# The second attention of a two-layer program: scores in four row groups, and a new order of TensorE's work per batch

### What is the reference?

```python
# second attention: q is the normed x, k and v come from the 77 rows of ctx; 16 heads of 8 features
qh, kh, vh = split_heads(q @ Wq.T + bq), split_heads(k @ Wk.T + bk), split_heads(v @ Wv.T + bv)
scores = einsum('bhsd,bhtd->bhst', qh, kh) / sqrt(8)
scores = where(mask, scores, -1e9)
out = einsum('bhst,bhtd->bhsd', softmax(scores), vh)
x = x + concat_heads(out) @ W0.T + b0
```

### Which lines change?

The 128 feature rows are split into four row groups of 32, four heads each. The key block of a batch becomes 308 columns wide: row group k holds the keys of its own four heads, zero outside each head's 8 features. Each group's product (32 rows, 308 columns) goes to a PSUM bank of its own, banks 0 to 3, and the masks are put into all four banks first. All 16 key blocks have room in SBUF; nine are built early and seven after the first mixture. The copies of queries and values go: TensorE reads them in place, and the loops are unrolled. VectorE takes the maxima of all four banks in one instruction and subtracts in two. TensorE's round is now scores of b, head transpose of b-3, values of b-2, projection of b-3, transposes of b-1; the last transposes share bank 7 with the head transpose and the projection, and ScalarE does the large weight copies ahead of the exponential and the last copy behind it. Layer norm transposes for the router use bank 3, and the choice of experts of the third group runs in earlier rounds.

```diff
+HG = NH // 4
+CG = HG * SC
+GH_SLOTS = -(-4 * N // CG)
...
-        kblk, gh, act_hi, sil, u1 = room([("kblk", [P, 4, CA + CB])],
+        kblk, gh, act_hi, sil, u1 = room([("kblk", [P, B, CG])],
...
-        bank = [ctx.enter_context(nc.psum_tensor(f"bank{i}", [P, 512], F32)) for i in range(8)]
+        s_banks = ctx.enter_context(nc.psum_tensor("bank", [P, 4, 512], F32))
+        bank = [s_banks[:, i, :] for i in range(4)] + \
+               [ctx.enter_context(nc.psum_tensor(f"bank{i}", [P, 512], F32)) for i in range(4, 8)]
+        s_heads = s_banks[:, :, 0:CG].rearrange("p g (h s) -> p g h s", s=SC)
...
-            def key_block(b, slot):
-
-                for lo, n_s, off in ((0, SA, 0), (SA, SB, CA)):
-                    pool.tensor_tensor(
-                        kblk[:, slot, off:off + NH * n_s].rearrange("p (h s) -> p h s", h=NH),
-                        k1T[:, ds(b, 1), lo:lo + n_s].broadcast_to([P, NH, n_s]),
-                        head_of[:].unsqueeze(2).broadcast_to([P, NH, n_s]), ALU.mult).then_inc(kb_done, 1)
+            def key_block(b):
+
+                pool.tensor_tensor(kblk[:, slot_of_batch(b), :].rearrange("p (h s) -> p h s", h=HG),
+                                   k1T[:, b:b + 1, :].broadcast_to([P, HG, SC]),
+                                   sel4[:, 2, :].unsqueeze(2).broadcast_to([P, HG, SC]), ALU.mult).then_inc(kb_done, 1)
...
+            pool.wait_ge(k1_done, 3)
+            pool.wait_ge(c_sel4, 3)
+            pool.wait_ge(c_split, 1)
+            for b in range(B - GH_SLOTS):
+                key_block(b)
...
-            def queries(b, j):
-
-                since(pool, s1_ps, b * 3, -3)
-                pool.tensor_copy(qt[:, j % 2, :], wideT[:, ds(b * P, P)]).then_inc(qt_done, 1)
-
-            def values(b, j):
-
-                since(pool, o1_ps, b, -1)
-                pool.tensor_copy(vt[:, j % 2, :, :].rearrange("p k n -> p (k n)"),
-                                 v1[:, ds(b, 1), :, :].rearrange("p o k n -> p (o k n)")).then_inc(vt_done, 1)
-
...
+            for b in range(B - GH_SLOTS, B):
+                key_block(b)
+                if b == B - GH_SLOTS:
+                    ln_scale(LN_C + 2, 2)
+                    add_bias(G - 1)
+                    decoded_scale(G - 1)
+            ln_scale(LN_C + G - 1, G - 1)
+            pool.wait_ge(dn_done, G * TPG)
+            pool.wait_ge(dg_done, G)
+            pool.memset(gsp[:], 0.0).then_inc(c_misc, 1)
+            for g in range(G):
+                ln_scale(LN_D + g, 0, 0)
...
-            def scores1(b, j, between):
-                hide = hide1[:, ds(b, 1), :]
-                for bk, lo, n_s, nh, o in ((0, 0, SA, NH // 2, 0), (1, 0, SA, NH // 2, CA // 2), (2, SA, SB, NH, CA)):
-                    since(pe, s1_shifted, b * 3, bk - 2)
-                    mm(bank[bk][:, 0:nh * n_s], ident_h[:], hide[:, :, lo:lo + n_s].broadcast_to([P, nh, n_s]),
-                       start=True, stop=False, skip_group_check=True)
-                    if bk == 0:
-                        pe.wait_ge(qt_done, b + 1)
-                        pe.wait_ge(kb_done, b * 2 + 2)
-                    mm(bank[bk][:, 0:nh * n_s], qt[:, j % 2, :], kblk[:, j % 4, o:o + nh * n_s],
-                       start=False, stop=True, skip_group_check=True).then_inc(s1_ps, 1)
-                    if bk == 0:
-                        between()
+            def scores1(b):
+                hide = hide1[:, b:b + 1, :].broadcast_to([P, HG, SC])
+                since(pe, s1_shifted, 2 * b, 0)
+                for k in range(4):
+                    if k == 3 and b >= 8 and b % 4 == 0:
+                        pe.wait_ge(xnT_done, LN_D + b // 4 - 1)
+                    mm(bank[k][:, 0:CG], ident_h[:], hide, start=True, stop=False, skip_group_check=True)
+                pe.wait_ge(q1_done, b // TPG + 1)
+                pe.wait_ge(kb_done, b + 1)
+                for k in range(4):
+                    rows = slice(32 * k, 32 * (k + 1))
+                    last = mm(bank[k][:, 0:CG], wideT[rows, b * P:(b + 1) * P], kblk[rows, slot_of_batch(b), :],
+                              start=False, stop=True, skip_group_check=True)
+                last.then_inc(s1_ps, 1)
 
             def weights_T(b, j):
                 pe.wait_ge(e1_done, b + 1)
-                pe.wait_ge(pTa_done, b)
+                since(pe, pTa_done, b, 0)
                 for c in range(NA):
-                    last = tr(bank[3 + c // 4][:, P * (c % 4):P * (c % 4 + 1)], e1[:, j % 2, P * c:P * (c + 1)], ident[:])
+                    last = tr(bank[4 + c // 4][:, P * (c % 4):P * (c % 4 + 1)], e1[:, j % 2, P * c:P * (c + 1)], ident[:])
                 last.then_inc(pTa_ps, 1)
-                pe.wait_ge(pTb_done, b)
+
+            def last_weights_T(b, j):
+                since(pe, pTb_done, b, 0)
+                since(pe, x3_done, b, -1)
                 for c in range(2):
-                    last = tr(bank[5][0:RB, P * c:P * (c + 1)], e1[:, j % 2, CA + RB * c:CA + RB * (c + 1)], ident[:])
+                    last = tr(bank[7][0:RB, P * c:P * (c + 1)], e1[:, j % 2, CA + RB * c:CA + RB * (c + 1)], ident[:])
                 last.then_inc(pTb_ps, 1)
 
             def values1(b, j):
-                pe.wait_ge(at1_done, b)
-                pe.wait_ge(vt_done, b + 1)
+                since(pe, at1_done, b, 0)
                 pe.wait_ge(pTb_done, b + 1)
                 for c in range(2):
                     mm(bank[6][:, E * DV * c:E * DV * (c + 1)], pTb[:, j % 2, P * c:P * (c + 1)],
-                       vt[0:RB, j % 2, 1, E * DV * c:E * DV * (c + 1)], start=(c == 0), stop=False, skip_group_check=True)
+                       v1[0:RB, b, 1, E * DV * c:E * DV * (c + 1)], start=(c == 0), stop=False, skip_group_check=True)
                 pe.wait_ge(pTa_done, b + 1)
                 for c in range(NA):
                     last = mm(bank[6][:, 2 * DV * c:2 * DV * (c + 1)], pTa[:, j % 2, P * c:P * (c + 1)],
-                              vt[:, j % 2, 0, 2 * DV * c:2 * DV * (c + 1)], start=False, stop=True, skip_group_check=True)
+                              v1[:, b, 0, 2 * DV * c:2 * DV * (c + 1)], start=False, stop=True, skip_group_check=True)
                 last.then_inc(o1_ps, 1)
 
             def heads_T(b, j):
                 pe.wait_ge(at1_done, b + 1)
-                pe.wait_ge(x3_done, b)
+                since(pe, x3_done, b, 0)
+                pe.wait_ge(pTb_done, min(b + 2, B))
                 tr(bank[7][:, 0:P], at1[:, j % 2, :, :].rearrange("p h d -> p (h d)"), ident[:]).then_inc(at1T_ps, 1)
 
             def project1(b):
...
                    skip_group_check=True).then_inc(y1_ps, 1)
 
             def logits1(g, bk=6, o=LG1):
+                if g == 0:
+                    pe.wait_ge(ld_f1, 16 * N_F1)
                 pe.wait_ge(xnT_done, g + (LN_D + 1))
                 for t in range(TPG):
                     last = mm(bank[bk][:, o + t * E:o + (t + 1) * E], xnT[:, P * t:P * (t + 1)], wr[:],
...
-            def attention1(b, j, first, logits_before=None, before_weights=lambda: None):
-
-                turn = lambda: heads_T(b - 3, j - 3) if first >= 3 else None
-                if first < B:
-                    scores1(b, j, turn)
-                else:
-                    turn()
-                if first >= 3:
+            def attention1(b, queries_mm=lambda: None, logits=None):
+                j = b % 4
+                if b < B:
+                    scores1(b)
+                queries_mm()
+                if logits is not None:
+                    pe.wait_ge(at1_done, b - 2)
+                    logits1(logits)
+                if b >= 3:
+                    heads_T(b - 3, j - 3)
+                if logits is not None:
+                    pe.wait_ge(lg_done, G + logits + 1)
+                if 2 <= b < B + 2:
+                    values1(b - 2, j - 2)
+                if b >= 3:
                     project1(b - 3)
-                if logits_before is not None:
-                    pe.wait_ge(lg_done, logits_before)
-                if 2 <= first < B + 2:
-                    values1(b - 2, j - 2)
-                before_weights()
-                if 1 <= first < B + 1:
+                if 1 <= b < B + 1:
                     weights_T(b - 1, j - 1)
-
-            for b in range(4):
-                if b == 3:
-                    pe.wait_ge(ld_f1, 16 * N_F1)
-                    pe.wait_ge(dc_done, G)
-                    q1(G - 1, 7, 7)
-                    pe.wait_ge(q1_done, G)
-                attention1(b, b, b)
-            with pe.Fori(1, G) as i:
-                def router_T():
-
-                    pe.wait_ge(x3_done, i * 4 + 1)
-                    ln_transpose(i + (LN_D - 1))
-
-                for j in range(4):
-                    attention1(i * 4 + j, j, 4, i + (G - 1) if j == 0 else None,
-                               router_T if j == 3 else lambda: None)
-                pe.wait_ge(at1_done, i * 4 + 2)
```

(219 more changed lines are left out.)

31 lines of the change are left out of this document (4 added, 27 removed).

### Where does the old version spend its time?

One profiled execution on the slowest core, in us unless ns is written; L12 is line 12 of the kernel. 1 busy time (PEld: TensorE's weight loads), 2 busy tenths in 40 slices (PEclk: granted clock), 3 DMA queues, 4 the chain that ended last, 5 costly groups with the idle time before them and its releaser, 6 DMA issues.

```text
span 443.6 us, 6291 instructions
## 1 busy us (share of the span) xinstructions
PE 386.4 (87%) x1843; PEld 261.7 (59%) x1843; DVE 316.5 (71%) x779; ACT 180.7 (41%) x307; POOL 155.0 (35%) x173
## 2 busy tenths in 40 slices
PE   2879778888999967579998998999887999999995
PEld 2557463453344423264777686687755777777773
DVE  3879982268777766973887777677499877767763
ACT  1324313644535424141443333244445555545552
POOL 1582410000002147551326415201043555555553
PEclk9967695999999969875998988899879999999998
DMA  7683000000000000000000000000000000000000
GB/s 186 141 209 84 0 2 0 1 1 0 0 2 0 1 1 2 0 0 1 0 2 0 0 0 0 0 0 0 1 1 1 0 3 24 0 24 0 0 24 24
DMA packets 18441, 8.17 MB, mean 18 GB/s; under 512 B 6719, under 2 KB 18419, under 8 KB 18419
## 3 DMA queue, kind: packets, MB, share of 16 engines
q1 hardware_dynamic: 17899, 7.67, 7.1%
q10 hardware_dynamic: 520, 0.24, 0.2%
HBM read 6.86 MB, written 1.05 MB: 18 GB/s over the span
## 4 chain that ended last, share of the span: by engine, by line
PE 45%; DVE 12%; issue 11%; ACT 4%; POOL 1%; DVEq 0%; ACTq 0%; POOLq 0%
PE bank L923 10%; PE bank L1002 5%; PE bank L871 5%; PE bank L896 4%; PE bank L880 3%; PE bank L778 3%; DVE mx L1648 3%; PE bank L762 2%; ACT room_a L1203 1%; PE bank L866 1%; PE bank L794 1%; PE bank L785 1%; DVE xn L1332 1%; PE bank L842 1%; PE bank L943 1%
## 5 line engine op out<-in xcount | busy, mean ns | idle before, releaser
L580 POOL TENSOR_TENSOR act_lo<-act,act_hi 128x512 fp32r<-128x512 f32 x48 | 62.2, 1297 | 52.0 <-ACT act_hi L1249 52.0
L1750 DVE TENSOR_TENSOR act<-bank,u 128x512 f32<-128x512 f32 (+1 forms) x64 | 44.2, 690 | 6.2 <-DVE u L1743 4.7
L871 PE MATMUL bank<-kblk,qt 128*128 128x512 f32 (+1 forms) x96 | 45.3, 567 | 0.0
L1743 DVE TENSOR_TENSOR u<-bank,sil 128x512 f32<-128x512 f32 x48 | 33.1, 689 | 16.7 <-PE bank L923 14.0
L1244 ACT ACTIVATE sil<-bank 128x512 f32<-128x512 f32 x48 | 28.6, 597 | 39.6 <-PE bank L923 39.3
L1215 ACT ACTIVATE room_c<-room_c 128x1232 f32<-128x1232 f32 x16 | 19.7, 1232 | 59.4 <-DVE room_c L1660 59.4
L1641 DVE TENSOR_REDUCE mxa<-bank 128x8 f32<-128x512 f32 x32 | 21.9, 690 | 29.5 <-PE bank L871 29.4
L438 POOL TENSOR_TENSOR rstd<-mom,half 128x4 f32<-128x4 f32 x16 | 16.2, 1012 | 72.2 <-DVE mom L1313 72.2
L499 POOL TENSOR_TENSOR kblk<-k1T,head_of 128x1024 f32<-128x1024 f32 (+1 forms) x32 | 38.7, 1231 | 4.9 <-PE bank L778 4.9
L923 PE MATMUL bank<-wide_hi,w_hi 128*128 (+1 forms) x96 | 39.1, 407 | 0.8 <-DVE u L1743 0.8
L923 PE MATMUL bank<-wide_lo,w_hi 128*128 (+1 forms) x96 | 38.7, 403 | 0.0
(11 more groups left out here) (216 smaller groups left out, 847.3 us busy)
## 6 DMA issues: line engine op xcount, KB each, us to landing
f_w<-in_L_ffn_W SPq DMA_DIRECT2D x3, 768.0 KB, 10.0
x<-in_x SPq DMA_DIRECT2D x4, 256.0 KB, 4.7
out<-x SPq DMA_DIRECT2D x4, 256.0 KB, 2.3
we<-in_L_ffn_We SPq DMA_DIRECT2D x3, 256.0 KB
room_a<-in_ctx SPq DMA_DIRECT2D x1, 616.0 KB
room_c<-in_mask_BxSxS_fk SPq DMA_DIRECT2D x1, 616.0 KB, 6.7
mask<-in_mask_Bx1xSxS_bf SPq DMA_DIRECT2D x1, 154.0 KB, 4.5
enc_w<-in_L_ffn_enc_W SPq DMA_DIRECT2D x1, 128.0 KB
```

Of the source, the lines that this page charges most:

```text
L580: pool.tensor_tensor(act_lo[:, j % 4, :], act[:, j % 2, :], act_hi[:, j % 4, :].bitcast(F32), ALU.subtract).then_inc(act_lo_done, 1)
L871: mm(bank[bk][:, 0:nh * n_s], qt[:, j % 2, :], kblk[:, j % 4, o:o + nh * n_s], start=False, stop=True, skip_group_check=True).then_inc(s1_ ...
L1743: v.tensor_tensor(u1[:, j % 2, :], bank[2 + j % 2][:], sil[:, j % 2, :], ALU.mult).then_inc(u1_done, 1)
L1750: v.tensor_tensor(act[rows, j % 2, :], bank[bk][rows, :], u1[rows, j % 2, :], ALU.mult).then_inc(act_done, 1)
```

### How fast was the old version?

| | before |
|---|---|
| time, median of 3 runs | 446.96 us (444.24 to 447.62) |
| the profiled execution's own time | 445.33 us |
| its span in the profile | 443.6 us |
| busy in the whole span: PE, DVE, ACT, POOL | 386.4, 316.5, 180.7, 155.0 us |
| first and last score product (L871) start | 175.2 and 301.7 us |
| 206 to 345 us: PE, DVE, ACT, POOL busy | 128.57, 105.79, 54.71, 44.13 of 139.00 us |
| the small maximum (L1648), its run at 262.68 us, with GpSimd idle | 0.17 us |
| granted TensorE clock in 206 to 345 us, share of full speed | 0.90 |

### What happened to the run time?

Change in run time: +1.7%.

| | median, us | range, us | ratio to the kernel before |
|---|---|---|---|
| kernel before | 447.29 | 444.24 to 447.62 | 1 |
| changed kernel | 455.25 | 452.71 to 460.20 | 1.0174 (95%: 1.0098 to 1.0249) |
| changed kernel, timed again on another chip | 454.88 | 452.72 to 455.13 | 1.0219 (95%: 1.0152 to 1.0286) |

A forecast was written before the change was run, and what follows sets the result against it. TensorE was taken to bound the kernel where the change acts, with some stops for VectorE and the router. Rounds falling from 8.4 to 7.5 us save 13.5 us over 15 rounds: 433 us forecast, range 420 to 446.

The forecast's parts named there:

- TensorE bounds the stage, 8.4 us a round on average: Second attention's score-product stage: TensorE holds it, with stops for VectorE and the router; 15 rounds of 8.4 us on average.
- Up to 2.6 us of score products a round go: TensorE's score products: six instructions, 3.5 us a round; four row groups side by side need a quarter, saving up to 2.6.
- Contention leaves the stage: VectorE's small maximum took 0.864 us, against 0.17 with GpSimd idle; most GpSimd key blocks and all its copies leave the stage.
- The loop through ScalarE takes 7.1 us: Head transpose waits for the previous round's last weight copy: 3.48 us products, 2.79 ScalarE work, 0.8 head transpose and hand-offs.
- Router rounds add 1.5 us every fourth: In the stage, every fourth round takes about 1.5 us more for the router, making 7.5 us a round on average.
- The parts ahead and behind were left as they are: The kernel before and after the stage of score products: no change in time was forecast there.
- The rival: TensorE idles in ScalarE's loop, clock falls, row groups run serially, rounds reach 8.8 us: 453 us; slower by over 1%: 0.12.

### Why was the prediction wrong?

The changed kernel takes 455.25 us where 433 (420 to 446) was forecast. **The main cause is the new order of ScalarE's queue.** It put the exponential behind the two large copies and ahead of the small weight copy that the next head transpose waits for, and ahead of the router's copy too. With the exponential alone moved ahead of the two large copies the kernel took 444.11 us instead of 454.88, as long as the kernel before (445.76 on that chip). As it was, the stage became 3.3 us shorter instead of 13.5, and the losses ahead of it (4.2 us) and behind it (8.0 us) made the kernel slower than before.

The ten last rounds of the stage show where the time went (from the sixth to the sixteenth batch's score products; six plain rounds, and four of the two routers):

| kernel | ten rounds, us | six plain | four of the routers | TensorE busy | TensorE idle | granted clock |
|---|---|---|---|---|---|---|
| before | 79.96 | 42.7 | 37.2 | 75.73 | 4.23 | 0.91 |
| changed | 84.94 | 40.5 | 44.4 | 77.23 | 7.71 | 0.75 |
| changed, exponential moved | 74.58 | 38.4 | 36.2 | 71.81 | 2.77 | 0.79 |
| changed, score products over 128 rows | 80.94 | 39.9 | 41.0 | 75.99 | 4.95 | 0.92 |

The moved exponential gave back 10.4 us here, 8.2 of them in the router rounds. About half is idle time of TensorE that went; the other half is the same work done in less busy time. A plain round at full clock fell from 6.58 to 5.33 us, but most are not at full clock: TensorE's busy time in the ten rounds rose by the change, from 75.73 to 77.23 us, though at full clock its work in a plain round fell from 6.60 to 5.43 us. How the cost of the low clock divides between the waits and the narrow products was not told apart. Also not tried: a bank of its own for the last weight transposes, which now share one with the head transpose and so make it wait for the small copy.

- **TensorE bounds the stage, 8.4 us a round on average: right as a reading, wrong as the yardstick.** The 8.4 us mix plain rounds, 6.6 us at the best and all of it TensorE work at full clock, with router rounds of 11.0 and 11.8 us and early rounds of up to 13.1. They also count the last batch's score products in: from first product to first product it is 8.3 us.
- **Up to 2.6 us of score products a round go: the mechanism was right, the size was not.** The row groups run side by side: eight score instructions take 0.80 us, and 2.24 us with all 128 rows, both at full clock. That is 1.44 us. The forecast counted six instructions of 0.59 us one after the other, 3.5 us; but the two instructions of a product overlap, and one product of the three is narrower. The three took 1.02, 1.02 and 0.53 us at full clock. The Trainium skill, "TensorEngine Tiling (Array Packing)", section "Theoretical Speedup", gives up to 4x for a dimension of 32 or less; this case shows 2.24 / 0.80 = 2.8x, with the start and the end of the group in it.
- **Contention leaves the stage: right, but it was not gone.** GpSimd's busy time in 100 us of the stage fell from 35.08 to 3.02 us. Nine key blocks moved to a place where VectorE splits the biases, and there a cast of 96x128 took 721 ns instead of 222.
- **The loop through ScalarE takes 7.1 us: near.** Its parts were right (copies 0.589, exponential 1.243, weight copy 0.375 us); the 0.8 us allowed for hand-offs was too much, and it measured 6.60 us at full clock. The six plain rounds take 6.75 us on average, less than forecast.
- **Router rounds add 1.5 us every fourth, so that a round takes 7.5 us on average: this is the step in the stage that failed.** The two rounds of a router take 22.6 and 21.8 us, 8 us more than two loops of 7.1. They took 17.6 and 19.7 before, 4.4 and 6.5 us more than two rounds of 6.6, so the trace of before did not support 1.5 us either, and the gain was reckoned against an average that held all of it. What the runs showed in its place is the same queue and the clock: with the exponential moved the two rounds take 18.4 and 17.9 us. In the first router round TensorE waits 1.17 us for the small weight copy and 1.25 us for the router's copy; the 16 products behind the first wait take 3.17 us at a granted clock of 0.56, and 1.91 us at full clock with the exponential moved. The sum also left TensorE's clock as it was; in these ten rounds it fell from 0.91 to 0.75.
- **The parts ahead and behind were left as they are: wrong by 12.2 us, the other half of the error.** Ahead, the key blocks slow VectorE: from the first bias cast to the last value product it is 16.0 us instead of 12.9, and 12.9 again with the key blocks built later. Behind, the third group's router work now ends after the last score product, and from there to the first gated product it is 30.9 us instead of 22.9, with 8.3 us of idle TensorE instead of 3.6 and a granted clock of 0.81 instead of 0.86. Two waits of 1.82 and 0.84 us there were taken away by another order of the gate weights, which made a new one of 1.44 us; the stretch became 2 us shorter and the time did not measurably change (ratio 1.0215, beside 1.0219). What makes up the rest of it stays open.
- **The rival, idle TensorE in the loop, a falling clock, row groups one after another, rounds of 8.8 us and 453 us in all: right in two of its three steps, and near in its time partly by luck.** TensorE did idle in the loop, and the granted clock fell from 0.92 to 0.74 between 206 and 306 us. The row groups did not run one after another, rounds averaged 8.2 us, and over half of the error lies outside the stage. Score products over all 128 rows bring the clock back to 0.93 and the time, in spite of the added work, to 451.80 us; so the falling clock was a cause of its own, beside the queue.

With the three orders put back and the narrow products kept, the kernel took 438.15 us beside 441.84 for the kernel before on that chip. So the row groups, with the copies and contention that went with them, are worth 1 to 2%, without an interval, and the orders that came with them cost more than that.

### What carries over to other kernels?

When a change makes an engine's work shorter, find the loop that will hold the round next and compare it with the round that the engine held, kind by kind, not with the average over rounds of several kinds; and ask whether the shorter work will run at the same clock. In a queue that runs in order, an instruction that another engine waits for should stand ahead of long ones that nobody waits for yet; one moved line was worth 10.8 us here. Work that is moved out of a stage lands somewhere: read what runs at that time on the engines that it disturbs.

### What did the runs show of the hardware that was not expected?

- **A busy TensorE at half clock.** In one router round of the changed kernel TensorE is busy 10.70 of 10.95 us, and the granted clock is 0.57, so it runs at 1.2 GHz, the lower of its two levels, for most of the round. With score products over all 128 rows in place of 32 the clock over 100 us is 0.93 instead of 0.74, though TensorE's share of busy time only rises from 0.91 to 0.94. The cost of narrow products thus includes the clock at which the products around them run: 16 products on 18 columns took 1.91 us at full clock and 3.17 us at a granted clock of 0.56. Idle time is not what tells these runs apart: with the exponential moved TensorE is busy for 0.96 of the last ten rounds at a clock of 0.79, and with the 128 rows for 0.94 at 0.92. Whether it is the rows or the time that the products take which counts was not told apart.
- **What GpSimd does to VectorE.** While GpSimd multiplied two inputs in SBUF, VectorE's 96x128 instructions took 1.9 to 3.2 times as long (687 ns for 289, 721 for 222), read against the same instructions in the run with the key blocks built later. The Trainium skill, "GPSIMD Engine Reference", section "8. Key points", says that GpSimd shares its SBUF interfaces with VectorE and contends with instructions that have two SBUF inputs or a 2-port mode. For the subtraction, which has two (687 ns for 289), the trace agrees and shows the size; the cast has one input, and no run shows in which mode it works.
